# Attention inside a fused transformer kernel: the value products one block behind their scores

**Profiler page.** One profiled execution on the slowest core, in us unless ns is written; L12 is line 12 of the kernel. 1 busy time (PEld: TensorE's weight loads), 2 busy tenths in 40 slices (PEclk: granted clock), 3 DMA queues, 4 the chain that ended last, 5 costly groups with the idle time before them and its releaser, 6 DMA issues.

```text
span 1474.6 us, 32702 instructions
## 1 busy us (share of the span) xinstructions
PE 1382.1 (94%) x12926; PEld 605.3 (41%) x12926; DVE 1180.2 (80%) x1426; ACT 1115.6 (76%) x1956; POOL 561.6 (38%) x487
## 2 busy tenths in 40 slices
PE   6789999999999999998688999999999999999986
PEld 3312222222222222222255556555656555555552
DVE  3599999999999999991477777777777777787753
ACT  3629999999999999997356677766677766667763
POOL 3300001031101110110566566556667666676620
PEclk9959999999999999999699999999999999999998
DMA  3932311221121111101211111111111111111102
GB/s 92 269 146 95 95 45 41 54 54 38 38 54 54 38 38 33 32 16 34 53 35 30 30 23 37 31 30 38 30 23 38 31 37 30 30 34 27 30 1 58
DMA packets 52642, 71.58 MB, mean 49 GB/s; under 512 B 12003, under 2 KB 24077, under 8 KB 52365
## 3 DMA queue, kind: packets, MB, share of 16 engines
q1 hardware_dynamic: 52493, 69.50, 17.6%
HBM read 24.52 MB, written 23.33 MB: 32 GB/s over the span
## 4 chain that ended last, share of the span: by engine, by line
PE 40%; ACT 5%; issue 3%; DVE 2%; POOL 2%; DMA 0%; POOLq 0%; SPq 0%; ACTq 0%; DVEq 0%
PE ps_qk L1081 7%; PE ps_turn L1133 4%; PE ps_turn L1095 4%; PE ps_sim L1147 4%; PE ps_b L1178 4%; PE ps_a L1254 3%; PE ps_turn L1070 3%; PE ps_sim L1117 2%; PE ps_turn L1161 2%; PE ps_b L1212 1%; PE ps_a L1204 1%; ACT q_t L1379 1%; ACT v_aug L1352 1%; PE ps_b L1185 1%; PE ps_sim L1110 1%
## 5 line engine op out<-in xcount | busy, mean ns | idle before, releaser
L705 DVE TENSOR_REDUCE row_max<-ps_max 128x1 f32<-128x1024 f32 x512 | 584.0, 1213 | 2.8 <-PE ps_max L749 1.6
L677 ACT ACTIVATE probs<-ps_score 128x512 f32<-128x512 f32 x1024 | 540.4, 597 | 29.0 <-PE ps_score L774 17.0
L749 PE MATMUL ps_max<-k_stack,q_stack 48*128 48x512 bf16 x1024 | 330.5, 396 | 9.1 <-PEq L142 5.0
L774 PE MATMUL ps_score<-q_stack,k_stack 51*128 51x512 bf16 x1024 | 316.5, 384 | 7.1 <-ACT probs L677 6.8
L790 PE MATMUL ps_out<-probs,v_slots 128*16 128x256 f32 x4096 | 314.1, 385 | 0.0
L1690 POOL TENSOR_TENSOR turned<-unit,table 128x1024 f32<-128x1024 f32 x64 | 150.9, 2358 | 250.0 <-DVE unit L1533 250.0
L577 POOL TENSOR_TENSOR max_parts<-zeros,row_max 128x16 bf16<-128x16 f32 x32 | 7.1, 221 | 509.1 <-DVE row_max L705 509.1
L774 PEld LDWEIGHTS ps_score<-q_stack,k_stack 51*128 51x128 bf16 x1024 | 68.5, 93 | 236.6 <-ACT probs L677 216.1
L1694 POOL TENSOR_TENSOR turn_sin<-unit,table 128x512 f32<-128x512 f32 x128 | 160.2, 1274 | 0.0
L1698 POOL TENSOR_TENSOR turned<-turned,turn_sin 128x1024 f32<-128x1024 f32 x64 | 151.1, 2361 | 5.0
L790 PEld LDWEIGHTS ps_out<-probs,v_slots 128*16 128x16 f32 x4096 | 70.6, 94 | 179.0 <-issue 89.4
(11 more groups left out here) (184 smaller groups left out, 2076.8 us busy)
## 6 DMA issues: line engine op xcount, KB each, us to landing
v_mix<-v_aug SPq DMA_DIRECT2D x128, 130.0 KB, 2.3
part_rows<-qk_parts SPq DMA_DIRECT2D x48, 256.0 KB, 5.9
head_rows<-head_out SPq DMA_DIRECT2D x32, 256.0 KB, 3.3
q_stack<-part_rows SPq DMA_DIRECT2D x32, 192.0 KB, 4.7
k_stack<-part_rows SPq DMA_DIRECT2D x32, 192.0 KB, 5.6
x_tok<-in_L_attn_x_dram SPq DMA_DIRECT2D x8, 256.0 KB, 3.3
q_stack<-max_rows SPq DMA_DIRECT2D x128, 3.0 KB
xa<-head_rows SPq DMA_DIRECT2D x4, 512.0 KB, 5.1
```

What stands on the lines that cost most here:

```text
L677: nc.scalar.activation(probs[:, n % RING, h], ps_score[slot % BANKS][:, :], ACT.Exp, scale=ATT_SCALE).then_inc(bank_read, 1)
L705: nc.vector.tensor_reduce(row_max[:, c, h, q:q + 1], ps_max[k % 2][:, :, :].rearrange("p a k -> p (a k)"), AX.X, ALU.max).then_inc(max_tak ...
L749: mm = nc.tensor.matmul(ps_max[k % 2][:, half, :], t["q_stack"][rows, 2 * j + pair, q * P:(q + 1) * P], t["k_stack"][rows, 2 * j + pair, h ...
L774: nc.tensor.matmul(ps_score[slot % BANKS][:, :], t["k_stack"][rows, 2 * j + pair, k * P:(k + 1) * P], t["q_stack"][rows, 2 * j + pair, c * ...
```

**Old kernel.**

| | before |
|---|---|
| median of 3 runs | 1475.47 us (1474.64 to 1476.94) |
| the profiled execution, timed | 1476.77 us |
| its span in the trace | 1474.6 us |
| TensorE busy | 1382.1 us (94%) |
| VectorE busy | 1180.2 us (80%) |
| ScalarE busy | 1115.6 us (76%) |
| GpSimd busy | 561.6 us (38%) |
| granted TensorE clock, mean | 0.97 |
| last exponential of the attention ends | 690.25 us (683.78 + 6.47) |

**Task.**

```python
scores = jnp.einsum('bhqd,bhkd->bhqk', q, k) * scale    # (4, 16, 1024, 1024), scale = 1/sqrt(8)
attn = jax.nn.softmax(scores, axis=-1)
ctx = jnp.einsum('bhqk,bhkd->bhqd', attn, v)
```

**Patch.** Three constants and one condition. `VALUES_AT` is the score ahead of which a block's first value half is issued; `LAG` is how many blocks the values stand behind the scores; `TURN` is the place of the transposed maxima and keeps its number, 22. The second half of the values stands at the block's end, except in block `LAG - 1` of each chunk, where both halves stand ahead of score `VALUES_AT`. The output copy of ScalarE moves from behind the second exponential of a chunk's block 1 to behind the fourth exponential of its block 0.

```diff
--- before.py
+++ after.py
@@ -412,11 +412,11 @@
     QT = CH // P
     BLOCKS = 2 * KT
     POS = QT * GH
-    VALUES_AT = 2
-    TURN = VALUES_AT + GH * 5
+    VALUES_AT = 3
+    TURN = GH * 5 + 2
     SLOTS = KT * GH + 1
     LEAD = KT + 4
-    LAG = 2
+    LAG = 1
     RING = 4
     BANKS = 3
     ROWS_INC = 16 * GH
@@ -676,7 +676,7 @@
                             act.wait_ge(bank_ready, used(g, c, slot))
                             nc.scalar.activation(probs[:, n % RING, h], ps_score[slot % BANKS][:, :], ACT.Exp,
                                                  scale=ATT_SCALE).then_inc(bank_read, 1)
-                            if i == 1 and n % KT == LAG - 1 and not (first and j == 0 and n < KT):
+                            if i == GH - 1 and n % KT == LAG - 1 and not (first and j == 0 and n < KT):
                                 keep_out(g if n >= KT else g - 1, 0 if n >= KT else 1)
 
             keep_rows(0, 0, 1)
```

**Predicted.** VectorE's row maxima were taken to set the pace; the second maximum tile's buffer cycle of 2.59 us against 2.28 made each chunk 2.94 us longer, 30.5 chunks 90 us, giving 1565 us, range 1535 to 1582.

**Effect.** New time over old: 1.0713, so slower.

| | before | after |
|---|---|---|
| median | 1475.06 us (1473.44 to 1476.94, 4 runs) | 1582.12 us (1582.00 to 1583.32, 4 runs) |
| ratio, 95% interval | | 1.0713 (1.0697 to 1.0728) |
| span of the profiled execution | 1474.6 us | 1581.2 us |
| wait of the maxima's weight loads for VectorE (110 to 690 us; 110 to 790 us) | 11.4 us, 30 times | 113.2 us, 211 times |
| mean length of a chunk | 18.25 us | 21.60 us |

The change made the kernel 7.1% slower. A chunk's length is read between two copies of transposed maxima on ScalarE (line 649), which happen once per chunk: before, 30 chunks lie between 115.42 and 663.05 us; after, between 119.93 and 767.83 us.

The account below looks back on a forecast made before the run.

Parts of the forecast that it names:

- all of the cycle's wait lies on the path: In-order TensorE: exponentials, transposes and next scores queue behind the waiting matmul, so the whole 90 us counts.
- The cycle's sum: Buffer of the second maximum tile: 0.31 + 0.56 + 0.45 + 1.21 + 0.06 = 2.59 us per block, against 2.28.
- the block with both value halves in the gap: First block of each chunk, both value halves between the tile's halves: 3.02 us.
- The estimate of 0.43 us for a second value half: Extra time in each chunk's first block: 0.56 us less some 0.13 of changing over.
- a chunk takes 7 x 2.59 + 3.02 = 21.15 us: Chunk of eight blocks: seven at the cycle's length and a longer first one, 2.94 us more than before.
- 30.5 had been put at 90: Maxima computed ahead in 15 of 16 groups and four blocks of the last: 30.5 chunks x 2.94 = 90 us.
- a few tenths less: At the very end of the attention, the shorter lag was to spare only a few tenths.
- VectorE sets the pace: Where the change acts, row maxima idle 2.8 us in all; one per 1.14 us, 18.2 us per chunk.
- The later output copy waits for nothing: The output copy, moved later, was to meet finished values, with no wait.
- The other way: Waiting matmul finds its reduction done, VectorE stays full and loses its 2.8 us idleness: 1472 us; chance of faster 0.05.

**Why the prediction was right, and where it was short.**

The direction, the mechanism and most of the size were right: 1565 us was forecast, 90 more than before, and 1582.1 was measured, 107 more. That lies a tenth of a microsecond beyond the upper end of the range, 1582.

**Main cause.** The change put half of the value products between the two half matmuls that fill the block's second maximum tile. The tile has one of two buffers, and the next filling must wait until VectorE has reduced it. First half to values 0.32 us, values to second half 0.56, to the reduction 0.45, the reduction 1.22, the release 0.06: the cycle takes 2.61 us, and six of a chunk's eight blocks took 2.61 (the other two 2.89 and 3.04) where the eight had averaged 2.28 each. The weight loads of the maxima waited 113.2 us for VectorE instead of 11.4. With the place of the values changed and the lag left at two, the kernel took 1578.3 us, 7.0% more than before; with the lag and the output copy changed and the place left, 1494.5. With the maximum taken over half of the keys, so that the reduction lasts 0.69 us in place of 1.22, the new order took 1484.3 us and the old one 1471.9, one run each: of the 107 us between them 12 were left. And with the values in their new place, but both halves of the tile behind them, an ordinary block took 2.40 us, which is the 2.19 that a block took on TensorE before and 0.22 for a half matmul that no longer runs beside a score, with no wait of the maxima for VectorE from 110 to 740 us. That kernel still took 1547.3 us, as its own order costs 1.91 us per chunk.

**One matmul waits and all behind it wait.** The prediction said that all of the cycle's wait lies on the path, as TensorE works in order. In the trace of the kernel after, the weight load for the tile waits 0.53 us up to 440.98; the last exponential that the values need, 0.60 us from 439.66, was done at 440.26, but the values do not start in the wait, and follow 0.32 us behind it. In the Trainium skill, "TensorE: Matmul & The Clock Gate", section "The mechanism", matmuls are "strict FIFO, no reordering". The trace agrees: a wait for a side product stops the main product too.

**The cycle's sum** was given as 2.59 us and measured 2.61; the block with both value halves in the gap as 3.02 and measured 3.04. The estimate of 0.43 us for a second value half held: 3.04 less 2.61 is 0.43. The trace of the kernel before has it too: a score starts 0.99 us after the start of two value halves (433.59 to 434.58), and 0.56 after that of one.

**The step that was mis-sized: "a chunk takes 7 x 2.59 + 3.02 = 21.15 us".** It counted seven like blocks. One of them carries the transpose of the maxima, which takes a score bank: the third score then waits 0.50 us for ScalarE, and the block takes 2.89 us, 0.30 more than it was counted. Some 0.02 us in each of the others, and a chunk before of 18.25 instead of 18.2, make the rest. The chunk took 21.60, so the loss per chunk was 3.34 instead of 2.94 us: 30 chunks came to 100.3 us where 30.5 had been put at 90.

**A term that was missing.** In the last group the granted clock fell to 1.2 GHz and stayed there, and the end of the attention took 35.0 us instead of 28.65, 6.35 us more. The prediction had expected a few tenths less there. The kernel with both halves of the second maximum tile behind the values makes no maxima in this part, and so runs the same order there as the changed kernel. From its last copy of transposed maxima at 735.13 us to 17.25 us later its exponentials start at the same distances as those of the changed kernel from 767.83 us on, and one score waits 0.78 us for ScalarE in both. Then its clock stays full:

```profile
750.00:755.00 5.00, 4.22 (x36) 1.17 (x39) 1.51 (x2) 4.97 (x11) 0.00 (x0) 1.00 0.00 0
755.00:760.00 5.00, 5.00 (x49) 1.27 (x41) 0.00 (x0) 4.73 (x10) 0.00 (x0) 1.00 0.00 0
```

Its end took 29.17 us. So 5.83 of the 6.35 us go with the clock, and the new order by itself made the end 0.52 us longer, where a few tenths less had been forecast; with the place alone changed, and the lag left at two, the end took 28.61. The same work at the same times came once with the fall and once without, so what TensorE does in this stretch does not by itself explain it, and the cause stays open.

**"VectorE sets the pace"** was half of the truth. It had no gaps (idle 2.8 us in all), and the prediction took that as proof. But with reductions 43% shorter the old order's chunk still took 18.2 us, while TensorE and ScalarE were busy for 17.8 and 17.5 of them. The Trainium skill, "Perfetto Trace Analysis", section "Identifying the Most-Contended Engine", takes the engine with the highest occupancy as the bottleneck and has it optimized first. Here VectorE had the highest, 36.46 of 36.50 us, and shortening its work brought under 6 us of 1477 in one run, less than the runs of one kernel differ by (1472.6 to 1481.0). The measurement decides: a full engine can stand beside another limit of the same length. For the forecast it made no difference, since the new cycle is longer than both.

**"The later output copy waits for nothing"** held. The values behind it waited 0.2 us for the copy in the whole changed kernel. With the values one score earlier and the same place of the copy they waited 0.7 us in each of 30 chunks, 20.3 us together.

**The other way** of the prediction, that the waiting matmul finds its reduction done, did not occur: the wait of 0.53 us stands in the ordinary blocks, and 211 waits in 30.5 chunks are seven in eight blocks.

**What to carry to other kernels.**

Where one in-order engine fills small buffers for another as a side job, look at how long each buffer is held: first write to last write, plus the wait and the work of the reader, plus the release. Moving a block of unrelated work by one place can put it between first and last write, and the buffer's cycle can then pace everything, though no instruction got longer. Before moving work in such a stream, write down what stands between the halves of each shared tile, count the odd blocks (transposes, chunk starts) one by one and not as copies of the usual one, and check that tiles also become ready evenly, not in bunches.

**What the runs showed of the hardware that was not expected.**

- A granted clock of 1.2 GHz can last while TensorE's records, whose ends are modelled, are full. In the kernel after it was 0.50 from 790 to 800 us, with 5.00 of 5.00 us busy in both windows; in a kernel with both halves of the second maximum tile behind the first values it was 0.50 from 110 to 130 us with 19.91 of 20 us busy. In the nearly same kernel with both halves ahead of those values it was 0.96 in that stretch. The two copies of transposed maxima at 97.2 and 150.5 us of the one lie 53.3 us apart, those of the other, at 97.3 and 139.7, 42.4 us. How much of these 10.9 us is the clock and how much the order is not separated; at the end of the attention, where two kernels run the same order, the clock alone went with 5.8 us.
- A reduction's record lasts 1.22 us, yet two with no gap take 2.36, so one starts 1.14 us after the other. The 16 reductions of a chunk so take at least 16 x 1.14 = 18.2 us on VectorE, but the release of a buffer comes after 1.22 us and another 0.06: for throughput and for a cycle different lengths count.
